# Attention in sixteen heads and a routed feed-forward: the value product of a step issued ahead of the score products of that step

## The diff under test

The call of `values(m - 1)` moves from behind the two score products of slot k = 0 to ahead of them. Nothing else is changed.

```diff
                                 for k in range(4):
                                     u = 2 * m + k // 2
                                     group, t, place_ = u // 8, u // 2 % 4, 2 * (u // 8) + u % 2
+                                    if "cur" in has and k == 0 and m:
+                                        values(m - 1)
                                     if "cur" in has and k % 2 == 0:
 ...
                                         ins.then_inc(s_s1, 1)
-                                    if "cur" in has and k == 0 and m:
-                                        values(m - 1)
                                     for name in tiles_of(m, k, has):
                                         tile(name)
```

## The program it belongs to

```python
def _L0_attn_ref(x, Wq, bq, Aq, Bq, ...):            # x: 32 x 512 x 256, 16 heads of 16
    Q = _lora_linear(x, Wq, bq, Aq, Bq).reshape(N, S, HEADS, HEAD_DIM)
    K = ...; V = ...
    energy = jnp.einsum('nqhd,nkhd->nhqk', Q, K) / jnp.sqrt(jnp.float32(HEAD_DIM))
    attn = jax.nn.softmax(energy, axis=-1)
    out = jnp.einsum('nhqk,nkhd->nqhd', attn, V).reshape(N, S, EMBED)
    return _lora_linear(out, Wo, bo, Ao, Bo)

x = _layernorm(x + _L0_attn_ref(x, ...), axis=-1)
x = _layernorm(x + _L0_ffn_ref(x, ...), axis=-1)
```

## The kernel as it stood

| what | value |
|---|---|
| median of 3 runs | 4621.1 us |
| the profiled execution's own time | 4627.82 us |
| its span | 4626.1 us |
| PE busy | 4301.7 us (93%) |
| DVE busy | 3322.3 us (72%) |
| ACT busy | 2417.2 us (52%) |
| mean granted clock of TensorE | 0.972 of full speed |

### One profiled run, no edit

One profiled execution on the slowest core, in us unless ns is written; L12 is line 12 of the kernel. 1 busy time (PEld: TensorE's weight loads), 2 busy tenths in 40 slices (PEclk: granted clock), 3 DMA queues, 4 the chain that ended last, 5 costly groups with the idle time before them and its releaser, 6 DMA issues. The chain is left out here.

```text
span 4626.1 us, 77021 instructions
## 1 busy us (share of the span) xinstructions
PE 4301.7 (93%) x27200; PEld 2689.2 (58%) x27200; DVE 3322.3 (72%) x6508; ACT 2417.2 (52%) x5160; POOL 1298.9 (28%) x1367
## 2 busy tenths in 40 slices
PE   4899999999999999999999999999998789999998
PEld 2355555555555555555555555555554468888887
DVE  5576777677777767677767777667777858887875
ACT  1555555555555555555555555555555434444433
POOL 1122222222222222222222222222221234344343
PEclk7899999999999999999999999999998889999998
DMA  4222222222222222222222222222110112122221
GB/s 134 86 66 65 65 65 70 68 70 68 70 66 65 65 65 66 71 74 65 65 65 70 72 70 72 70 65 65 61 44 15 36 38 80 65 65 80 65 69 60
DMA packets 192670, 307.41 MB, mean 66 GB/s; under 512 B 40420, under 2 KB 80292, under 8 KB 192294
## 3 DMA queue, kind: packets, MB, share of 16 engines
q1 hardware_dynamic: 190358, 301.95, 20.4%
q10 hardware_dynamic: 1936, 0.53, 0.1%
HBM read 182.52 MB, written 117.71 MB: 65 GB/s over the span
## 5 line engine op out<-in xcount | busy, mean ns | idle before, releaser
L837 DVE TENSOR_REDUCE nmax<-PS 128x2 f32<-128x1024 f32 x1024 | 1247.1, 1220 | 370.5 <-PE PS L1103 369.0
L722 ACT ACTIVATE probs<-PS 128x1024 f32<-128x1024 f32 x1024 | 1047.8, 1023 | 638.3 <-PE PS L1088 637.5
L676 POOL TENSOR_TENSOR pl_own<-pl_own,recl 128x768 f32<-128x768 f32 x192 | 282.7, 1472 | 1042.5 <-DVE recl L901 1042.5
L947 PE MATMUL PS<-probs,vx 128*17 128x512 f32 x4096 | 552.1, 611 | 0.0
L1088 PE MATMUL PS<-qs,ks 50*128 50x512 f32 x2048 | 517.3, 500 | 33.8 <-ACT probs L722 29.4
L1103 PE MATMUL PS<-ks,qs 48*128 48x512 f32 x2048 | 449.0, 433 | 78.9 <-DVE nmax L837 58.0
L1088 PEld LDWEIGHTS PS<-qs,ks 50*128 50x128 f32 x2048 | 195.9, 184 | 363.4 <-issue 277.3
L708 ACT ACTIVATE pl_own<-PS,nml 128x256 f32<-128x256 f32 (+1 forms) x768 | 337.4, 451 | 132.6 <-DVE nml L848 69.2
L1103 PEld LDWEIGHTS PS<-ks,qs 48*128 48x128 f32 x2048 | 199.3, 190 | 162.4 <-DVE nmax L837 108.4
L1303 ACT ACTIVATE ph<-PS,nmh 128x257 f32<-128x257 f32 x256 | 118.2, 475 | 322.4 <-DVE nmh L1335 322.4
L636 POOL TENSOR_TENSOR xn<-xn,b_o 128x1024 f32<-128x1024 f32 x32 | 75.5, 2359 | 620.9 <-DMA xn<-in_x_dram 620.9
(11 more groups left out here) (240 smaller groups left out, 9067.0 us busy)
## 6 DMA issues: line engine op xcount, KB each, us to landing
parts_d<-parts SPq DMA_DIRECT2D x256, 256.0 KB, 2.0
qs<-parts_d SPq DMA_DIRECT2D x768, 64.0 KB, 2.2
ks<-parts_d SPq DMA_DIRECT2D x768, 64.0 KB, 2.2
xT_s<-in_xT_dram SPq DMA_DIRECT2D x32, 512.0 KB, 3.8
xn<-in_x_dram SPq DMA_DIRECT2D x32, 512.0 KB, 4.0
norm_d<-xn SPq DMA_DIRECT2D x32, 512.0 KB, 2.6
light_d<-x SPq DMA_DIRECT2D x32, 512.0 KB, 3.4
probs<-norm_d SPq DMA_DIRECT2D x32, 512.0 KB, 4.8
```

Of the source, the lines that this page charges most:

```text
L676: nc.gpsimd.tensor_tensor(wide, wide, recl[:, h, 0:3].rearrange("p (j a) -> p j a", a=1) .broadcast_to([P, 3, 2 * P]), ALU.mult).then_inc( ...
L722: nc.scalar.activation(probs[:, 2 * (n % 3):2 * (n % 3) + 2, :], PS[:, 2:4, :], ACT.Exp).then_inc(s_p, 1)
L837: nc.vector.reduce_max(top[:, u // 2 % 4, u % 2, :], PS[:, into:into + 2, :], AX.X, negate=True).then_inc(s_max, 1)
L947: ins = nc.tensor.matmul(PS[32 * r:32 * r + W1, PV_BANK, :], vx[par][:, t, 4 * hg + r, :], probs[:, 2 * ((32 * curs + 2 * m + r // 2) % 3) ...
```

## On the chip

Run time went up by 2.6%.

| kernel | median (us) | ratio to before, 95% interval |
|---|---|---|
| before | 4623.17 (4 runs) | |
| value product ahead of the scores | 4741.01 (4 runs, 4739.05 to 4744.67) | 1.0257 [1.0239, 1.0275] |

The change makes the kernel 118 us slower. These lines of the page of the kernel after show where engines wait. The columns are line, engine, operation, tiles, count, busy time and mean; behind the last bar stand the idle time before the group and what ended it. L1090 and L1105 are the score products of the current and of the next sequence (L1088 and L1103 before).

What follows compares the result with a forecast made beforehand. TensorE was taken to set the pace of most of a phase; 1.4 us lost less 0.6 us given back leaves 0.8 us a phase, 26 us in 32 phases, about 20 us after slack: 4641 us, range 4600 to 4685 us.

Steps and rivals of the forecast that it cites:

- the steps that the prediction named: Steps 3, 10, 12 and 14, with little work beside the scores, where the moved value product was to delay the readers.
- step 3: No tile in its first half: the score and exponential chain stays and 0.98 us come in front.
- steps 10, 12 and 14: Second part of a phase, little work beside the scores: losses of 0.5, 0.4 and 0.5 us.
- covered waits: Waits in the steps between the light ones, covered by the value product: perhaps 0.6 us a phase given back.
- steps 3 to 5: Step 3's 0.98 us delay against a 0.62 us wait for the maximum covered in step 5: about zero together.
- later waits take up part of the rest: Slack that later waits absorb, bringing the loss from 26 us in 32 phases to about 20 us.
- VectorE is packed there: VectorE is packed for the two steps after step 3, so the 0.98 us delay lasts.
- The rival with steps 3 to 5 on the winning side: VectorE's gaps absorb 0.98 us, two more 0.62 us waits covered: 0.4 us gained a phase; faster by over 0.3%: 0.22.

## Looking back

### Why the prediction was wrong

The change was predicted to cost 20 us (4641 us, range 4600 to 4685 us); it costs 118 us. The direction was right, and so was the mechanism in the steps that the prediction named; the loss was about six times the forecast.

**Main cause, shown.** The value product and the current scores wait for the same exponential, so ahead of the scores the product can't use an idle gap. It takes 0.98 us. Behind the scores, in a half-step (from one pair of score products to the next) with few other tiles, it fills the time in which exponential and maximum read the scores; ahead of them that time is idle (1.32 us on the weight loads in step 3, 0.88 us on the matmuls) and the product adds to it. With it put back behind the scores in six light steps alone (3, 8, 10, 12, 14, 15) the kernel took 4628.7 us instead of 4741.0: 112 us came back, and the kernel before took 4619.4 us beside it. With three quarters of the product's columns left out in three steps of four, the order cost 45.7 us instead of 118 us, though with more time at the lower clock in both kernels.

**The light steps of the steady phases.** The prediction priced step 3 at 0.98 us and steps 10, 12 and 14 at 0.5, 0.4 and 0.5 us. Medians of the half-steps over 23 phases, against the kernel before, give 0.99, 0.70, 0.40 and 0.40 us; of the 0.70 us 0.48 lie in the half-step that the prediction priced and 0.22 in the one ahead of it. In the main this held, but the list was too short: step 8 loses 0.29 us, the second half of step 15 another 0.50 us, and step 13 0.21 us.

**The failed step: what is given back.** The prediction said that covered waits give back about 0.6 us a phase outside steps 3 to 5, that those three come to zero, and that later waits take up part of the rest. Measured: steps 3 to 5 come to a loss of 0.55 us (0.99 lost, 1.04 given back in step 4, 0.60 lost from there to step 5). VectorE is packed there, as the prediction said itself. The wait for the maximum that the product covers in the first half of step 4 comes back in the second half: there the kernel after has TensorE wait for it, and then for VectorE's next result (L907), 1.11 us where the kernel before waited 0.69 us. (L1090 and L1105 are the current and the next scores.)

```profile
1720.28 0.19 PEld L1090 LDWEIGHTS PS<-qs,ks 50*128 50x128 f32 x2 [0.33 <-ACT probs L722]
...
1721.24 0.19 PEld L1105 LDWEIGHTS PS<-ks,qs 48*128 48x128 f32 x2 [0.78 <-DVE nmax L837]
...
1722.85 0.47 PE L224 MATMUL PS<-xlT,wl 128*128 128x512 f32 x1 [1.11 <-DVE xlT L907]
```

The kernel before, second half of step 4 in another phase:

```profile
1993.81 0.19 PEld L1103 LDWEIGHTS PS<-ks,qs 48*128 48x128 f32 x2
...
1995.14 0.47 PE L224 MATMUL PS<-xlT,wl 128*128 128x512 f32 x1 [0.69 <-DVE xlT L907]
```

Outside them only step 7 gives something back, 0.11 us. In steps 9 and 13 the next scores had waited for the maximum (they started 0.55 us behind the current ones, at the median, and now 0.11 us), and that wait is gone; but there the value product opens a group of heads and waits for ScalarE's copy out of its bank, which lengthened the half-step before by 0.52 us. The prediction did not look at that second wait of the moved call. By itself it is worth little: with the product put back behind the scores in steps 5, 9 and 13 alone the kernel took 4730.2 us. The medians show no later wait that takes up slack. Together the steady phase lost 3.05 us (3.36 us by the mean, which holds the phases with more time at the lower clock) where 0.8 us were forecast, in 29 phases 97 us instead of 23 us.

**The first phases, left out.** The prediction multiplied one steady phase by 32. The first phase has no tiles of a previous sequence, nearly every step of it is light, and it grew from 82.9 to 99.1 us. TensorE's clock fell there as well. The windows of the first phase, before and after (stretch, its length, busy times, then the granted clock and the DMA share and rate):

```profile
103.50:186.40 82.90, 64.49 (x293) 21.68 (x292) 43.21 (x44) 36.64 (x39) 7.52 (x8) 0.81 0.24 75
```

```profile
104.50:203.60 99.10, 75.67 (x293) 24.45 (x292) 43.13 (x44) 36.76 (x39) 7.52 (x8) 0.64 0.21 63
```

The granted clock fell from 0.81 to 0.64 of full speed, a mean of its two levels, 2.4 and 1.2 GHz, in a stretch where TensorE waits twice a step. With the light steps put back it is 0.64 as well, and the phase takes 95.7 us. No run separates the clock from the order, but the traces bound it. Step 14 of this phase runs at 1.2 GHz in both kernels and takes 5.11 us before and 5.67 us after, 0.56 us more. Steps 7 to 12 run at 2.4 GHz before and at 1.2 GHz after and take 22.5 and 35.2 us. With 0.56 us a step for the order, some 9 of the 16.2 us come with the clock (estimate). In the steady phases it is at most about 9 of 97 us, as the phases without a stretch at the lower clock alone grew by 3.04 us each. So of the 118 us some 100 are the order itself, and up to about 18 the lower clock that comes with it (estimate). "TensorE: Matmul & The Clock Gate" of the Trainium skill, section "HAM oscillation — how this bites in real kernels", tells of a matmul kernel in which a wait for a DMA in every turn of the loop drops the clock each time. Here the trace agrees in part: the clock falls where TensorE waits in every step, but the waits are mostly for the exponential, no idle time of the weight loads is over 1.9 us, and the clock stays low from 147 to 204 us instead of coming back in between.

**The rival with steps 3 to 5 on the winning side (4608 us)** did not come about as a whole. Its own part is real, though: with step 3 behind the scores and step 4 ahead, the phase is 0.94 us shorter up to step 4, and gives 0.62 us of that back by step 5.

### What to carry to other kernels

On an engine that works in program order, independent work was worth most here behind the instruction whose result another engine must read, and in front of the next one that waits for that reader. Before such a call is moved, compare all its waits with those of what it passes, and go through every step of the pipeline, the fill phases too: the cost was its whole length (0.99 us for a product of 0.98 us) in the half-step that had nothing else to do. "Perfetto Trace Analysis" of the Trainium skill, section "Optimization Strategy", advises to find the gaps on the engine that counts and what blocks it; here the trace of the kernel after agrees, where the gap of 1.32 us in step 3 points to the exponential. The matmuls of the kernel before have no gap at that place, so the gaps of the old order do not show what the new one will cost.

### What the runs showed of the hardware

- TensorE's busy share says little of such a loss: 93% before and 91% after, with 2.6% more time. The idle times of the weight loads and of the readers show it.
- Parting two score products that had started 0.11 us apart cost about 0.2 us a step, although the same matmuls ran: the steps in which TensorE is full and nothing waits grew by 0.20 and 0.19 us with the value product between them.
- The granted clock can fall behind short waits. In step 4 of every second steady phase of the kernel after (twice from step 3 on) TensorE drops to the slow level for a while, in the phase below behind waits of 0.79 and 1.40 us on the weight loads; the same weight loads then take 0.33 instead of 0.19 us, and the phase is some 1.5 us longer. The phases in between have such waits too and keep the full clock; why was not found. Between 260 and 3480 us the record of the granted clock has 14 such stretches after (48 us together) and 7 before (38 us).

```profile
1950.11 0.19 PEld L1105 LDWEIGHTS PS<-ks,qs 48*128 48x128 f32 x2 [0.79 <-DVE nmax L837]
1951.69 0.19 PEld L224 LDWEIGHTS PS<-xlT,wl 128*128 128x128 f32 x1 [1.40 <-issue]
...
1952.26 0.19 PEld L224 LDWEIGHTS PS<-xlT,wl 128*128 128x128 f32 x1
...
1953.33 0.33 PEld L224 LDWEIGHTS PS<-xlT,wl 128*128 128x128 f32 x1
```
